# Key copies made by a masked multiply, a halved max boundary, and value products of 47 lower blocks summed undivided in two banks of their own

## The edit

Keys: the 16 DMAs go; ScalarE writes `kd` in four multiplies by a column of zeros and ones. Boundary: transposes, reduction, spreading and negation are done in halves, and up00/up01 have banks of their own; the shift moves from PSUM (`ring`) to SBUF (`shift`). Value products: 47 blocks below 64 are no longer divided at the top query bit, and are summed in the two banks of `red`, which VectorE adds to `n_t`. Denominators: pieces of at most 32 columns of the upper blocks go from VectorE to GpSimd, and VectorE's sum moves from PSUM (`red`) to SBUF (`den_hi`).

```diff
+        shift = big[:, 12 * SEQ:13 * SEQ]
+        den_hi = big[:, 13 * SEQ:13 * SEQ + HALF]
+        side_acc = (red[:, 0:HALF], red[:, HALF:SEQ])
...
-        LOWP = [p for p in MAXP if p[1] < GAP[1]]
-        HIGHP = [p for p in MAXP if p[1] >= GAP[1]]
+        SMALL = 32
+        LOWP = [p for p in MAXP if p[1] < GAP[1] or p[3] <= SMALL]
+        HIGHP = [p for p in MAXP if p[1] >= GAP[1] and p[3] > SMALL]
...
-        UP_BANKS = (acc, red)
+        UP_BANKS = ((acc, ring[:, 1, :]), (ring[:, 0, :], ring[:, 0, :]))
...
-                for h in range(HEADS):
-                    p = slice(h * HD, (h + 1) * HD)
-                    sp.dma_start(kd[p, h % 4 * LO:(h % 4 + 1) * LO, :],
-                                 keys[p].rearrange("p (l j) -> p l j", l=LO)).then_inc(s_kx, 16)
...
-                pe.wait_ge(s_kx, it * 256 + 256)
+                pe.wait_ge(s_kx, it + 1)
...
                     for j, col, nj in ORDER[u]:
+                        apart = side_bank(j)
+                        if apart:
+                            which, jr = apart
+                            for off, n, rs in pieces(jr, nj, nbits=BITS - 1):
+                                for p in DIAGONAL:
+                                    last = mm(view_queries(side_acc[which][p, :], rs), vd[p, :, j],
+                                              view_block(score[p, col + off:col + off + n], rs),
...
+                            continue
...
+                    act.wait_ge(s_kev, n + 1)
+                    for m in range(4):
+                        last = A(kd[:, m * LO:(m + 1) * LO, :].rearrange("p l j -> p (l j)"), keys, ACT.Copy,
+                                 scale=sel[:, HEADS + m:HEADS + m + 1])
+                    last.then_inc(s_kx, 1)
...
-                dve.wait_ge(s_rtr, it + 1)
-                V.tensor_reduce(m_tok[:], ring[:, 0, :].rearrange("p (g l) -> p g l", l=LO), AX_X, ALU.max)\
-                    .then_inc(s_m, 1)
...
+                tops = (slice(HALF, SEQ), slice(BLOCKS // 2, BLOCKS)), (slice(0, HALF), slice(0, BLOCKS // 2))
+                for k, (cols, groups) in enumerate(tops):
+                    dve.wait_ge(s_rtr, it * 2 + k + 1)
+                    V.tensor_reduce(m_tok[:, groups], ring[:, 0, cols].rearrange("p (g l) -> p g l", l=LO), AX_X, ALU.max)\
+                        .then_inc(s_m, 1)
...
+                for k, (cols, groups) in enumerate(tops):
+                    dve.wait_ge(s_mb, it * 2 + k + 1)
+                    V.scalar_tensor_tensor(out=shift[:, cols].rearrange("p (i l) -> p i l", l=LO),
...
-                    last = V.tensor_tensor(s, view_queries(ring[:, 0, :], rs), s, ALU.add)
+                    last = V.tensor_tensor(s, view_queries(shift, rs), s, ALU.add)
...
-                    r = view_queries(red[:], rs)
+                    r = view_queries(den_hi, rs[1:] if rs[0][0] == "fix" and rs[0][1] == 1 else [["fix", rs[0][1] - 1, rs[0][2]]] + rs[1:])
...
+                dve.wait_ge(s_side, it + 1)
+                dve.wait_ge(s_ec, it + 1)
+                for which, below in enumerate((32, 16)):
+                    lacking = n_t[:].rearrange("p (a two r) -> p a two r", two=2, r=below * LO)[:, :, 0, :]
+                    V.tensor_tensor(lacking, side_acc[which].rearrange("p (a r) -> p a r", r=below * LO), lacking, ALU.add)\
+                        .then_inc(s_add, 1)
+                    dve.wait_ge(s_add, it * 2 + which + 1)
...
-                V.tensor_tensor(q_t[:, 0:HALF], red[:, 0:HALF], q_t[:, 0:HALF], ALU.add).then_inc(s_dend, 1)
+                V.tensor_tensor(q_t[:, 0:HALF], den_hi, q_t[:, 0:HALF], ALU.add).then_inc(s_dend, 1)
```

More of the change, by code:

```diff
@@ L56, in packing @@
         room[q] = 0
-    for j in sorted(js[1:], key=lambda j: (-block_cols(j), j)):
+    for j in sorted(js[1:], key=lambda j: (-block_cols(j), -j if block_cols(j) == HALF else j)):
         q = max(range(len(room)), key=lambda q: (room[q], q))
@@ L89, with pieces @@
        [c for j, c, _ in PLACE if j == BLOCKS // 2][0])
-def pieces(j, n, fixed_top=None, max_runs=2):
+def pieces(j, n, fixed_top=None, max_runs=2, nbits=BITS):
     held = {}
     if fixed_top is not None:
-        if j >> (BITS - 1) & 1:
+        if j >> (nbits - 1) & 1:
             if fixed_top:
                 return
-        held[BITS - 1] = fixed_top
+        held[nbits - 1] = fixed_top
     def runs(held):
         out = []
-        for k in range(BITS - 1, -1, -1):
+        for k in range(nbits - 1, -1, -1):
             kind = "fix" if (j >> k & 1 or k in held) else "free"
@@ L136, in split @@
             return
-        top = max(k for k in range(BITS) if not j >> k & 1 and k not in held)
+        top = max(k for k in range(nbits) if not j >> k & 1 and k not in held)
         yield from split({**held, top: 0})
@@ L173, with side_bank @@
 ORDER = [product_order(u) for u in range(SUNITS)]
-LAST_LOW = [j for blocks in ORDER for j, _, _ in blocks if j < BLOCKS // 2][-1]
 LAST_HIGH = ORDER[-1][-1][0]
+PV_ORDER = [j for blocks in ORDER for j, _, _ in blocks]
+def side_bank(j):
+    if j >> (BITS - 1) & 1:
+        return None
+    for which, k in enumerate((5, 4)):
+        if j >> k & 1:
+            if PV_ORDER.index(j) < PV_ORDER.index(1 << k):
+                return None
+            return which, (j >> (k + 1) << k) | (j & ((1 << k) - 1))
+    return None
+SIDES = [[j for j in PV_ORDER if side_bank(j) and side_bank(j)[0] == which] for which in range(2)]
+assert SIDES[0][0] == 1 << 5 and SIDES[1][0] == 1 << 4
+MAIN_LOW = [j for j in PV_ORDER if j < BLOCKS // 2 and not side_bank(j)]
+LAST_SIDE = max((u, at) for u, blocks in enumerate(ORDER) for at, (j, _, _) in enumerate(blocks) if side_bank(j))[0]
+LAST_LOW = MAIN_LOW[-1]
 FIRST_HIGH = [j for blocks in ORDER for j, _, _ in blocks if j >= BLOCKS // 2][0]
@@ L212, in adaln_kernel @@
         cnt = sb("cnt", [128, SEQ // 128])
-        sel = sb("sel", [128, HEADS])
+        sel = sb("sel", [128, HEADS + 4])
         floor = sb("floor", [128, BLOCKS])
@@ L296, in adaln_kernel @@
         s_vst = sem("v_stored")
-        s_kx = sem("diag_keys_loaded")
+        s_kx = sem("diag_keys_written")
         s_vx = sem("diag_values_loaded")
@@ L315, in adaln_kernel @@
         s_pv = sem("pv_done")
+        s_side = sem("side_sums_done")
+        s_add = sem("side_sums_added")
         s_denb = sem("den_spread")
@@ L352, in adaln_kernel @@
         PRE_LN, ITER_LN = 2 * BATCH, 4
-        M_STEPS, REC_STEPS = 2, 3
+        M_STEPS, REC_STEPS = 4, 3
         TILE_COLS = [slice(c * 128, (c + 1) * 128) for c in range(SEQ // 128)]
@@ L388, in adaln_kernel @@
         MAX_STEPS = NMAX + 4
-        LOWP = [p for p in MAXP if p[1] < GAP[1]]
-        HIGHP = [p for p in MAXP if p[1] >= GAP[1]]
+        UPPER = sum(p[1] >= GAP[1] for p in MAXP)
+        SMALL = 32
+        LOWP = [p for p in MAXP if p[1] < GAP[1] or p[3] <= SMALL]
+        HIGHP = [p for p in MAXP if p[1] >= GAP[1] and p[3] > SMALL]
         LOW_READ, HIGH_READ = ([sum(q <= u for q, *_ in part) if any(q == u for q, *_ in part) else 0
                                 for u in range(SUNITS)] for part in (LOWP, HIGHP))
+        MASK_AFTER = 13
+        UPPER_MASKED = sum(u <= MASK_AFTER for u, *_ in MAXP) + 2
         DEN_AFTER, SPREAD_AFTER = 0, 2
@@ L401, in adaln_kernel @@
         ACT_SLOT = {6: ["square0"], 8: ["log0", "rstd0"], 9: ["affine0"]}
-        MASK_AFTER = 13
         PE_EXP_SLOT = {1: ["up10"], 3: ["up11"], 5: ["down1"], 7: ["mean2"], 9: ["var2"]}
@@ L459, in load_attention @@
             def load_attention(it):
-                sp.wait_ge(s_kev, it + 1)
-                sp.sem_inc(s_past, 1)
-                sp.wait_ge(s_full, ONE + it * SUNITS)
-                for h in range(HEADS):
-                    p = slice(h * HD, (h + 1) * HD)
-                    sp.dma_start(kd[p, h % 4 * LO:(h % 4 + 1) * LO, :],
-                                 keys[p].rearrange("p (l j) -> p l j", l=LO)).then_inc(s_kx, 16)
                 sp.wait_ge(s_vev, ONE + it + 1)
@@ L479, in _ @@
             load_input(0)
-            sp.wait_ge(s_zero, 2)
+            sp.wait_ge(s_zero, 1)
             load_attention(0)
@@ L563, in tail @@
                     pe.wait_ge(s_lout, ONE + n + 2)
-                    if t or p:
+                    if t:
                         pe.wait_ge(s_gelu, i * 2 * FCH + FCH * t + 2 * p)
-                    if t and not p:
-                        pe.wait_ge(s_e0, min(i + 2, ITERS))
                     for c in range(2):
-                        mm(UP_BANKS[t][:, c * HALF:(c + 1) * HALF], w1[:, 2 * p + c, :], att[:, t * HALF:(t + 1) * HALF],
+                        mm(UP_BANKS[t][p][:, c * HALF:(c + 1) * HALF], w1[:, 2 * p + c, :], att[:, t * HALF:(t + 1) * HALF],
                            start=True, stop=True).then_inc(s_w1, 1)
@@ L602, in den_by_token @@
                 for c, cols in enumerate(TILE_COLS):
-                    last = mm(acc[:, c * HEADS:(c + 1) * HEADS], q_t[:, cols], sel[:], start=True, stop=True)
```

(60 more changed lines are left out.)

## The computation

```python
smask = (np.bitwise_and(i[:, None], i[None, :]) == 0)
scores = jnp.einsum('bhqd,bhkd->bhqk', q, k) * scale
scores = scores * smask
a = jax.nn.softmax(scores, axis=-1)
att = jnp.einsum('bhqk,bhkd->bhqd', a, v)
h = _ln(h + att.reshape(...) @ wo + bo_, g1, be1)
ff = _gelu(h @ w1 + b1_) @ w2 + b2_
h = _ln(h + ff, g2, be2)
```

## Where the time went without the edit

| what | value |
|---|---|
| median of 3 runs | 3474.58 us (3465.28 to 3476.34) |
| the profiled execution, its own time | 3474.78 us |
| its span in the trace | 3473.0 us |
| PE busy | 2976.6 us, 86% |
| DVE busy | 2564.4 us, 74% |
| ACT busy | 1787.6 us, 51% |
| POOL busy | 1329.5 us, 38% |
| chain that ended last | PE 50%, DVE 30%, ACT 10%, issue 8% |
| value products (L658), PE busy | 906.5 us, 37440 matmuls |
| den_by_token (L603) starts, two passes in turn | 1555.04 and 1678.32 us |

### Profiler output for the unedited kernel

How to read it: one execution, slowest core, us unless ns; L and a number is a source line. 1 busy time by engine, 2 the same in 40 slices (tenths; PEclk the granted TensorE clock), 3 DMA queues, 4 the chain that set the end, 5 groups by cost and what they waited for, 6 DMA issues and landing times.

```text
span 3473.0 us, 154754 instructions
## 1 busy us (share of the span) xinstructions
PE 2976.6 (86%) x67324; PEld 1935.1 (56%) x67324; DVE 2564.4 (74%) x9111; ACT 1787.6 (51%) x2037; POOL 1329.5 (38%) x2046
## 2 busy tenths in 40 slices
PE   5789888988998988898899898888988989855799
PEld 2656555665665665666566566556565656633333
DVE  3877778778778777878877878877787887735444
ACT  4354555564464555556556456555545545625222
POOL 2434533642642543454264254345335336400000
PEclk8899999999999999999999999999999999976899
DMA  3001101101101110110110111011011011020000
GB/s 110 8 26 48 40 11 49 48 7 45 49 24 28 48 28 24 49 45 6 48 49 22 29 49 27 25 49 37 14 48 48 3 48 40 3 97 0 6 9 9
DMA packets 60692, 117.62 MB, mean 34 GB/s; under 512 B 9841, under 2 KB 37873, under 8 KB 60065
## 3 DMA queue, kind: packets, MB, share of 16 engines
q1 hardware_dynamic: 56608, 95.58, 9.6%
q10 hardware_dynamic: 3456, 12.58, 1.3%
HBM read 66.18 MB, written 29.36 MB: 28 GB/s over the span
## 4 chain that ended last, share of the span: by engine, by line
PE 50%; DVE 30%; ACT 10%; issue 8%; DMA 1%; SPq 0%; DVEq 0%; ACTq 0%
PE acc L658 17%; PE ring L623 11%; DVE red L1034 10%; DVE red L1098 8%; PE ring L575 5%; ACT score L855 3%; DVE score L1070 3%; PE red L569 3%; PE acc L745 2%; PE acc L603 2%; PE ring L734 2%; PE ring L735 2%; ACT L763 2%; PE ring L586 1%; PE ring L515 1%
## 5 line engine op out<-in xcount | busy, mean ns | idle before, releaser
L623 PE MATMUL ring<-big 32*32 32x64 f32 (+5 forms) x26688 | 912.8, 291 | 178.1 <-issue 99.8
L658 PEld LDWEIGHTS acc<-score,big 32*32 32x32 f32 x37440 | 777.9, 135 | 314.1 <-issue 262.2
L658 PE MATMUL acc<-score,big 32*32 32x128 f32 (+6 forms) x37440 | 906.5, 248 | 48.2 <-issue 47.5
L1278 POOL TENSOR_TENSOR q_t<-q_t,score 128x64 f32<-128x64 f32 (+4 forms) x1728 | 860.1, 498 | 135.4
L623 PEld LDWEIGHTS ring<-big 32*32 32x32 f32 x26688 | 635.7, 136 | 465.1 <-issue 413.8
L1034 DVE TENSOR_TENSOR red<-red,score 128x32 f32<-128x32 f32 (+5 forms) x2520 | 759.8, 301 | 169.4 <-ACT score L855 98.4
L855 ACT ACTIVATE score<-ring 128x1024 f32<-128x1024 f32 (+3 forms) x456 | 419.8, 938 | 641.9 <-PE ring L623 641.7
L1070 DVE TENSOR_TENSOR score<-ring,score 128x64 f32<-128x64 f32 (+6 forms) x3312 | 662.8, 278 | 0.8
L875 ACT ACTIVATE score<-score 128x1024 f32<-128x1024 f32 (+3 forms) x456 | 430.2, 968 | 270.3 <-DVE score L1070 260.2
L1263 POOL TENSOR_TENSOR n_t<-big,n_t 128x1024 f32<-128x1024 f32 x24 | 56.8, 2365 | 1128.4 <-ACT n_t L870 1128.4
L1253 POOL TENSOR_TENSOR big<-big 128x512 f32<-128x512 f32 x240 | 301.9, 1258 | 449.3 <-DMA v_scratch<-big 432.3
(11 more groups left out here) (188 smaller groups left out, 2791.5 us busy)
## 6 DMA issues: line engine op xcount, KB each, us to landing
wb_s<-in_wb SPq DMA_DIRECT2D x24, 581.0 KB, 4.7
h_in<-h_scratch SPq DMA_DIRECT2D x24, 512.0 KB, 3.5
big<-big SPq DMA_DIRECT2D x384, 32.0 KB
v_scratch<-big SPq DMA_DIRECT2D x24, 512.0 KB, 2.8
big<-v_scratch SPq DMA_DIRECT2D x384, 32.0 KB
res<-h_scratch SPq DMA_DIRECT2D x24, 512.0 KB, 3.5
h_scratch<-att ACTq DMA_DIRECT2D x24, 512.0 KB, 3.3
wa_s<-in_wa SPq DMA_DIRECT2D x24, 193.5 KB, 2.5
```

Of the source, the lines that this page charges most:

```text
L623: last = mm(view_block(dst[p, c:c + n], rs), kd[p, :, j], view_queries(qry[p, :], rs), start=True, stop=True)
L658: last = mm(view_queries(acc[p, :], rs), vd[p, :, j], view_block(score[p, col + off:col + off + n], rs), start=(j == 0), stop=(j == LAST_H ...
L1278: P.tensor_tensor(r, r, s, ALU.add).then_inc(s_den, 1)
```

## Timing with the edit

The edit cost 7.6% of the run time.

The kernel after takes 3732.89 us (median of 4 runs, 3731.11 to 3734.09), against 3469.93 us for the kernel before in runs beside it (3463.61 to 3476.34). The ratio is 1.0757, with a 95% interval from 1.0733 to 1.0782: slower by 263 us, which is 11.0 us for each of the 24 passes.

A forecast was written before the change was run, and what follows sets the result against it. It took the pass end to be held by VectorE's 18.66 us chain of 64 denominator adds and by TensorE's key gap. About 6 us gained against about 9 us cost: near 3 us lost a pass, 72 us, so 3550 us, range 3360 to 3680.

The forecast's parts named there:

- The direction and the cause: Whole kernel: slower at 0.61, since shift adds reading two SBUF tiles and GpSimd's denominators hold VectorE; net loss near 3 us a pass.
- the size of the cost: Per pass: VectorE held for much of GpSimd's time, about 9 us after the slack of the gain.
- the last adds: VectorE's denominator adds at the pass end, now in SBUF too: they lose about 1 us.
- the first half of the shift stage: Early shifts of a pass: 8.91 us of VectorE idle time absorbs the holding there.
- the doubling: Second half of the shifts: about 13.5 us of shifts should about double beside GpSimd.
- The gain: Per pass: about 6 us gained, from fewer VectorE adds and the boundary in halves.
- The boundary: Boundary of a pass, done in halves: worth about 2 us.
- TensorE's idle time of 3.96 us: Before the next key products: the gap goes, but lies beside the VectorE chain and isn't added.
- the undivided products: Value products: undividing saves perhaps 1 us of TensorE a pass, not on the VectorE chain.
- count of pieces: Value products: undividing removes some 47 of 390 pieces and no columns.
- The end of the pass: VectorE's denominator chain: 5.7 us from adds that leave, less 1.4 us for two additions of the side banks.
- 24 adds of 0.24 us: Denominators: about 24 of 64 adds leave VectorE at roughly 0.24 us each, 5.7 us a pass.

## Review

### Why the prediction was partly wrong

**The direction and the cause were right.** The main cause of the measured loss is one part of the change: the shift moved from PSUM to SBUF, so that VectorE's 138 shift adds of a pass read two SBUF tiles while GpSimd's adds read SBUF too, and each holds the other. The shifts went from 0.278 to 0.404 us each, 18.1 us a pass. With the shift put back into PSUM, for which two feed-forward products had to give up their place, the changed kernel took 3332.37 us instead of 3732.89 us; with the shift alone put into SBUF the old kernel took 3847.06 us instead of 3471.82 us. With GpSimd's denominator adds cut to 8 columns and the shift still in SBUF, the changed kernel took 3352.96 us, so it is the two engines together and not SBUF as such.

The Trainium skill, in SBUF — State Buffer, section "Who interferes with whom", says that a DVE instruction with two SBUF inputs contends with a GpSimd instruction that reads SBUF, since its second input comes through a shared read interface. By that rule, the runs agree: the same shift add of 128 columns took 0.280 us with one SBUF input beside GpSimd, 0.282 us with two beside short GpSimd adds, and 0.401 us with two beside full ones.

**The step that failed is the size of the cost.** The prediction took 9 us a pass as the cost of VectorE being held, the last adds included and after slack (idle time of VectorE that a longer chain can use up); the shift's place alone cost 16.7 us. The largest error is the first half of the shift stage, which was put at nothing; the two others are smaller.

- It let VectorE's idle time in the first half, 8.91 us before the second feed-forward add, absorb all the holding there. But that idle time is a wait for TensorE's feed-forward products, and it comes behind the first nine shifts, on which the exponentials and TensorE wait. Those nine went from 2.81 to 6.71 us beside two long GpSimd instructions (2.59 and 1.89 us), and TensorE stood still for 3.40 us. From the first shift to the end of that idle time took 26.8 us in the mean of the kernel after and 21.7 us with the shift back in PSUM: 5.1 us a pass where the prediction had none, 3.9 of them in the first nine shifts. The idle time itself hardly shrank, 7.4 us against 7.0. Slack later in a stretch pays for nothing that is needed early.
- In the second half the doubling was forecast well, and too much slack was taken off it. In the passes shown the shifts there went from 14.1 to 27.3 us, near the forecast of 13.5 us more. From the end of the idle time to the first denominator add the kernel after took 30.4 us (1638.76 to 1669.13) where the one before took 20.7 us (1636.14 to 1656.86), 9.7 us more; in the means it is 11.0 us more than with the shift in PSUM. The prediction's 13.5 and 1 us less its slack gave 9, so it counted on some 5 us of slack; the waits of VectorE in this half of the kernel before were 3.4 us.
- It charged about 1 us for the last denominator adds, which the change moved to SBUF as well. Sixty-four adds took 18.66 us before; with 5.7 us for 24 of them taken off and 1 us put on, the forecast's terms give 14.0 us, and the 40 took 15.11 us. An add of 64 columns went from 0.232 to 0.297 us. With GpSimd's adds cut to 8 columns the same 40 took 12.9 us in the mean, so the move cost about 2.2 us.

**The clock was not in the sum.** The granted clock is the share of its full speed that TensorE was allowed. The pass shown begins like this in the kernel before and in the kernel after:

```profile
1555.04 1.93 PE L603 MATMUL acc<-sel,q_t 128*128 128x16 f32 x16 [0.66 <-DVE att L1106]
```

```profile
1552.87 3.57 PE L626 MATMUL acc<-sel,q_t 128*128 128x16 f32 x16 [5.51 <-DVE att L1160]
```

In the first, the 84 matmuls from 1555.04 on, these 16 and the key products behind them, took 4.15 us at a granted clock of 1.00 (2.4 GHz); in the second, the same 84 took 7.03 us at 0.54, near the lower level of 1.2 GHz. But the first is one of the good passes. Over all 24 passes of the kernel before, the 16 small matmuls took 1.93 to 1.96 us in 8, 3.56 us or more in 12, and values between in 4, with idle times of 0 to 2.3 us before them in all but one. In the kernel after 22 of 24 took 3.56 us or more, and its idle times were 3.6 us or longer. In the mean the 84 matmuls took 6.1 us before, 7.1 us after and 7.2 us with the shift back in PSUM, so the clock cost about 1 us a pass here, and not through the shift: it goes with the longer wait for VectorE's last adds, which the fastest of these kernels has too.

The shift's place has a clock effect of its own, elsewhere. In the stretch of the shifts the mean granted clock was 1.00 before and with the shift back in PSUM, but 0.90 after: TensorE waits there for VectorE, in the pass shown 8.00 us before the first projection for the next pass, and the four matmuls behind that wait took 3.78 us at 0.50, where they take 1.98 us without it. VectorE is the full engine of that part, so how much of this lies on the path wasn't shown. Over the whole execution the clock was 0.903 with the shift in SBUF and 0.938 with it in PSUM.

**The gain was right in sum, for partly wrong reasons.** The forecast was 6 us a pass. With the shift in PSUM, what is left of the change gains 139 us, 5.8 us a pass. The boundary gave 2.0 us, as forecast: from the merging of the maxima to the first shift 7.55 us before, 5.54 us after. TensorE's idle time of 3.96 us before the next key products, which the prediction did not add, is gone in the passes looked at of every run with the new key copies; TensorE waits before den_by_token instead.

The stretch of the shifts, full of TensorE work in both kernels, is 41.0 us in the mean with the shift in PSUM instead of 43.3: 2.3 us that the prediction left out, since it put the undivided products at 1 us of TensorE "not on this chain". They are on it. TensorE's busy time in the stretch fell by 1.3 us (42.1 to 40.7) and its waits by the rest. The prediction's count of pieces needs a correction: 9216 of 37440 matmuls went, and with eight matmuls in the trace for each piece (four diagonal blocks, each recorded twice) that is 48 pieces of 195 a pass, a quarter and not an eighth.

The end of the pass, for which 4.3 us were forecast, gave 2.1 (21.6 to 19.5 us in the mean), since VectorE's adds became slower in SBUF. The key products took 0.8 us longer, which the slower clock at the start of a pass covers. Together that is 5.6 us, the difference of the mean passes, 125.3 and 119.7 us.

**What moving the small pieces does was misread.** It was priced as 24 adds of 0.24 us. With the shift in PSUM and these pieces back on VectorE the kernel took 3723.25 us instead of 3332.37 us, 16.3 us a pass. The longer chain runs into GpSimd's ten running sums for the next pass's values, up to 1.3 us each, and its last twelve adds take 14.9 us, nearly every one held by one of them.

What each of the key copies, the halved boundary and the undivided products gives alone was not run, so their shares of the 5.8 us are read from stretches of two traces and not shown by runs. Nor was VectorE's denominator sum moved back to PSUM alone.

### What to carry to other kernels

Before an operand of a VectorE instruction is moved from PSUM to SBUF, look at what GpSimd does beside it: with two SBUF inputs, a short VectorE instruction can take as long as the GpSimd instruction that it meets (here an add of 0.2 us took 2.4 us beside one of 2.6 us), and many of them beside many cost both engines. A single instruction of such a kind in the old trace, one that ends just behind a GpSimd one, is enough to see it coming; its price is then summed over every meeting, the early ones that other engines wait for first. If GpSimd has long instructions at a known place, a chain that reads SBUF twice must end before them, and a few instructions less can be worth far more than their own time.

### What the runs showed of the hardware that was not expected

- The hold lasts as long as the GpSimd instruction, whatever the size of the add: beside GpSimd sums of 1.0 to 1.3 us, VectorE adds of 32 to 256 columns, which take 0.19 to 0.42 us just before, took 1.02 to 1.37 us each, one of 0.20 us excepted, and one of 8 columns took 2.43 us beside a GpSimd instruction of 2.44 us.
- It works both ways: with nothing changed but the place of VectorE's operand, GpSimd's 1728 adds went from 0.498 to 0.677 us in the old kernel.
- The length of GpSimd's instructions counts, and not their number: with as many GpSimd adds cut to 8 columns, the 129 shifts of a pass that meet them took 0.275 us in the mean, against 0.271 us with the operand in PSUM and 0.375 us beside the full adds.
- The granted clock at the start of a pass does not follow from the idle time before it alone: idle times of 4.1 us or more were followed by the slow 3.4 to 3.6 us for the 16 small matmuls in every pass of the kernel after and of the one with the shift back in PSUM, but in the kernel before 12 of 24 passes were slow as well, 11 of them behind 1.3 us of idle time or less.
